# A transformer block on one core: the reciprocal square roots of LayerNorm and q/k norm by one power operation each

## The chip, the core and the metric

The kernel runs on one core of a Trainium2 chip. The metric is the device time of one execution in microseconds (us), the median of several runs. Engines work side by side, each through its own instruction stream in order, and wait for each other by semaphores: TensorE (PE in the rows; PEld is its weight load), VectorE (DVE), ScalarE (ACT), GpSimd (POOL) and SyncE (SP), which only starts transfers here.

## The reference

One block of a conditioned transformer, 8 sequences (batches) of 128 tokens, 256 channels, 16 heads of 16 channels. Cut to what matters:

```python
def _ln(x):
    m = jnp.mean(x, axis=-1, keepdims=True)
    v = jnp.mean((x - m) ** 2, axis=-1, keepdims=True)
    return (x - m) / jnp.sqrt(v + LN_EPS)
...
ada = (jax.nn.silu(cond_BD) @ Wada.T + bada).reshape(Bs, 1, 6, Cx)
gamma1, gamma2, scale1, scale2, shift1, shift2 = [ada[:, :, i, :] for i in range(6)]
...
qn = q / jnp.maximum(jnp.linalg.norm(q, axis=-1, keepdims=True), 1e-12) * sm
kn = k / jnp.maximum(jnp.linalg.norm(k, axis=-1, keepdims=True), 1e-12)
scores = jnp.einsum('bhqd,bhkd->bhqk', qn, kn) + attn_bias
p = jax.nn.softmax(scores, axis=-1)
...
x = x + attn(_ln(x) * (scale1 + 1.0) + shift1) * gamma1
h = _gelu_tanh((_ln(x) * (scale2 + 1.0) + shift2) @ Wfc1.T + bfc1)
x = x + (h @ Wfc2.T + bfc2) * gamma2
```

Three places need a reciprocal square root per token: LayerNorm 1 and LayerNorm 2 (one value each) and the norm of q and k (32 values, one per head of q and of k).

## The kernel before

Work goes batch by batch: 128 tokens on 128 partitions. Eight batches run as a software pipeline. `plan()` sorts named steps by times written out by hand into one list, `SCHEDULE`, and every engine walks that list and does its own part of each step; so the order on each engine is fixed, and a step that waits holds up all that stands behind it on its engine. A batch has four units of attention (4 heads each) with the steps scores, max, exp, flip_p, p_hi, p_lo, values, o.

The steps that the prediction follows, for a batch `i`:

- `stats1` (for two batches at once): VectorE takes mean and variance (L550, L553), adds epsilon into `ln_a` (L556) and writes a first guess of the root into `rstd` by integer arithmetic on the bits (`rsqrt_guess`, L525). GpSimd refines it by three Newton rounds of four instructions (`rsqrt_steps`, L340 to L343).
- `norm1`: GpSimd writes xn (L366). `flip_x`: TensorE transposes it (L685, ps_misc). `modulate1`: ScalarE scales into h1T (L426), which needs the first `ada` matmuls (L699). `qkv`: TensorE (L714, L719), read by VectorE (L576, L581).
- `square` (ScalarE L433), `sums` (VectorE L586, L587, guess L525), `qk_norm` (GpSimd: `rsqrt_steps` on 32 columns, then `scale_h`, L382), `unit` (VectorE multiplies q and k, L591), `stack_hi` (ScalarE L444, L446), `stack_lo` (VectorE L598, L602), `flip_q`, `flip_k` (TensorE L685, ps_qk), `read_q`, `read_k` (ScalarE copies qT L452 and kT L467).
- `v_parts`: GpSimd splits v into three bf16 parts (L372 to L374).
- `stats2`: VectorE as in `stats1`, but for one batch, with `ln_h`, minus half of the argument (L641); GpSimd refines with three rounds of two instructions that take their scalars from columns (`rsqrt_column`, L351, L352). `norm2`: VectorE (L646). `flip_h2`, `modulate2`, `fc1` (TensorE L798, ScalarE L502, and after four tiles GpSimd squares, `u_sq`, L409, and VectorE makes `u_in`, L654), `gelu` (ScalarE u_th L510, VectorE hidT L663), `fc2` (TensorE L811), `out` (VectorE L530 into outT, then a transfer).

On GpSimd and VectorE, `link` puts a semaphore wait between two instructions that depend on each other on the same engine.

Of the kernel before, what the change touches and what calls it, by code (L numbers as in the profile page):

```python
# [25 lines left out]
BF16 = mybir.dt.bfloat16  # L26
I32 = mybir.dt.int32
ALU = mybir.AluOpType
# [3 lines left out]
P = 128  # L32
B, S, C, H = 8, 128, 256, 16
# [11 lines left out]
LN_EPS = 1e-6  # L45
NORM_EPS = 1e-12
LOG_MAX = float(np.log(np.float32(100.0)))
F32_MAX = 3.4e38
RSQRT_MAGIC = 1597463007.0
NEWTON = 3  # L50
GELU_IN = float(np.sqrt(2.0 / np.pi).astype(np.float32))
# [98 lines left out]
def block_kernel(nc: bass.Bass, x_tok, x_T, small, w_ada, w_qkv, w_proj, w_fc1, w_fc2, out):  # L150
    with ExitStack() as ctx:
# [49 lines left out]
        ln_a = sb("ln_a", [P, 2, B])  # L201
        ln_h = sb("ln_h", [P, B])
        ln_t = sb("ln_t", [P, 2, B])
        h1T = sb("h1T", [P, 2, KC, S])
# [3 lines left out]
        qk_y = sb("qk_y", [P, B, 2 * H])  # L208
        qk_t = sb("qk_t", [P, B, 2 * H])
        v_sb = sb("v_sb", [P, 2, H, D])  # L210
# [117 lines left out]
        def _(pool):  # L328
# [7 lines left out]

            def rsqrt_steps(x, y, t):

                for it in range(NEWTON):
                    link(nc.gpsimd.tensor_tensor(t, y, y, ALU.mult))  # L340
                    link(nc.gpsimd.tensor_tensor(t, t, x, ALU.mult))
                    link(nc.gpsimd.tensor_scalar(t, t, -0.5, 1.5, ALU.mult, ALU.add))
                    last = nc.gpsimd.tensor_tensor(y, y, t, ALU.mult)  # L343
                    if it < NEWTON - 1:
                        link(last)
                return last

            def rsqrt_column(x_half, y, t):

                for it in range(NEWTON):  # L350
                    link(nc.gpsimd.tensor_scalar(t, y, y, x_half, ALU.mult, ALU.mult))  # L351
                    last = nc.gpsimd.tensor_scalar(y, t, 1.5, y, ALU.add, ALU.mult)  # L352
                    if it < NEWTON - 1:
                        link(last)
                return last

            nc.gpsimd.memset(v3[:, :, :, 3 * D:VW], 1.0).then_inc(ones_set, 1)

            for step, i in SCHEDULE:
                if step == "stats1":  # L360
                    pool.wait_ge(stats1, i + 1)
                    b = slice(2 * i, 2 * i + 2)
                    link(rsqrt_steps(ln_a[:, 0, b], rstd[:, 0, b], ln_t[:, 0, b]))
                elif step == "norm1":
# [11 lines left out]
                elif step == "qk_norm":  # L376

                    pool.wait_ge(ss_done, i + 1)
                    if i == 0:
                        pool.wait_ge(scale_done, 1)  # L380
                    link(rsqrt_steps(ss[:, i], qk_y[:, i], qk_t[:, i]))
                    nc.gpsimd.tensor_tensor(qk_y[:, i, 0:H], qk_y[:, i, 0:H], scale_h[:], ALU.mult).then_inc(qk_rs, 1)  # L382
# [9 lines left out]
                elif step == "read_x1":  # L392

                    pool.wait_ge(x1_done, i + 1)
                    for m in range(KC):
                        last = nc.gpsimd.tensor_scalar(xT[:, m, cols(i)], x1T[:, m, cols(i)], g2b[:, m, i:i + 1],
                                                       None, ALU.add)
                    last.then_inc(xg2, 1)
                elif step == "stats2":
                    pool.wait_ge(stats2, i + 1)  # L400
                    b = slice(i, i + 1)
                    rsqrt_column(ln_h[:, b], rstd[:, 1, b], ln_t[:, 1, b]).then_inc(rstd2, 1)
                elif step == "fc1" and i[1] % GT == GT - 1:
# [110 lines left out]
        def _(dve):  # L514
# [7 lines left out]

            def rsqrt_guess(y, x):

                return nc.vector.tensor_scalar(y.bitcast(I32), x.bitcast(I32), -0.5, RSQRT_MAGIC, ALU.mult, ALU.add)  # L525

            def store_gated(b, dst, src, gate, plus):
# [18 lines left out]
            for step, i in SCHEDULE:  # L546
                if step == "stats1":
# [7 lines left out]
                    b = slice(2 * i, 2 * i + 2)  # L555
                    link(nc.vector.tensor_scalar(ln_a[:, 0, b], mv[:, 0, b, 1], LN_EPS, None, ALU.add))  # L556
                    rsqrt_guess(rstd[:, 0, b], ln_a[:, 0, b]).then_inc(stats1, 1)
                elif step == "ada":

# [305 lines left out]
```

## Time and profile before

| | |
|---|---|
| time, median of 3 runs | 230.01 us (229.78 to 232.08) |
| span of the profiled execution, first to last instruction | 229.4 us |
| mean granted TensorE clock | 0.881 |
| busy share of the span | PE 75%, DVE 66%, ACT 57%, POOL 56% |
| chain of work that ended last, share by engine | PE 42%, POOL 17%, ACT 13%, issue 12%, DVE 12%, DMA 2% |

The median is 0.6 us above the span of the profiled execution. The chain of work is followed back from the last instruction, at each step to what released it; "issue" is time in which an engine waited for nothing that the profile shows. TensorE's clock has two levels here, 1.2 and 2.4 GHz; the granted clock is 0.50 at the lower one.

### The profile page before, as it was taken

Reading aid. Unit: us, or ns where it says so; the run is one execution under the profiler, and the core shown is the slowest. Engines: PE = TensorE matmul, PEld = TensorE weight load, DVE = VectorE, ACT = ScalarE, POOL = GpSimd, SP = SyncE. Lnnn points to the kernel's source line nnn. Section 1 sums busy time; section 2 is a strip of 40 time slices with the busy share of each in tenths; the row PEclk is TensorE's granted clock in tenths of the full one; section 3 lists DMA queues with packets and bytes.
Section 4 is the critical chain, followed back from the end, with each engine's and each line's share of the span. In section 5 each row is a group of like instructions: output and inputs, shape, how many; then the busy total and the mean of one; then the engine's idle time right before and its main releaser. Section 6 shows DMA issues by size and latency. Waiting matters only on the chain.

```text
span 229.4 us, 4455 instructions
## 1 busy us (share of the span) xinstructions
PE 172.2 (75%) x1392; PEld 141.7 (62%) x1392; DVE 150.7 (66%) x550; ACT 129.8 (57%) x339; POOL 127.6 (56%) x285
## 2 busy tenths in 40 slices
PE   0569545757786788679979988997897789973954
PEld 0636524335464467559957975996786668962953
DVE  2255635376977977888798788978877876563051
ACT  2022234553657659938784895788579478631330
POOL 1485886056478666778477848747604744155110
PEclk9999855575599599999988997999799999998899
DMA  6996000000000000000000000000000000000000
GB/s 141 420 420 281 1 0 1 3 0 0 1 0 3 0 1 3 0 0 3 3 27 0 0 26 0 3 1 24 3 0 26 0 0 4 24 3 23 0 23 23
DMA packets 3926, 8.56 MB, mean 37 GB/s; under 512 B 320, under 2 KB 2368, under 8 KB 3392
## 3 DMA queue, kind: packets, MB, share of 16 engines
q1 hardware_dynamic: 3904, 8.29, 10.0%
q8 instruction: 11, 0.18, 0.3%
q14 instruction: 11, 0.09, 0.1%
HBM read 7.24 MB, written 1.05 MB: 36 GB/s over the span
## 4 chain that ended last, share of the span: by engine, by line
PE 42%; POOL 17%; ACT 13%; issue 12%; DVE 12%; DMA 2%; POOLq 0%; SPq 0%; DVEq 0%; ACTq 0%
PE ps_f L811 8%; PE ps_qk L714 8%; PE ps_u L685 7%; ACT e L460 5%; PE ps_f1a L798 3%; PE ps_f1b L798 3%; POOL u_sq L409 3%; PE ps_f1a L775 2%; PE ps_misc L685 2%; PE ps_u L740 2%; DMA xn<-x_tok_dram 2%; PE ps_misc L719 2%; DVE pT_lo L616 2%; POOL xn L366 2%; POOL ln_t L351 2%
## 5 line engine op out<-in xcount | busy, mean ns | idle before, releaser
L811 PE MATMUL ps_f<-hidT,wfc 128*128 128x128 f32 x256 | 39.4, 287 | 3.3 <-DVE hidT L663 3.3
L811 PEld LDWEIGHTS ps_f<-hidT,wfc 128*128 128x128 f32 x256 | 34.5, 200 | 4.4 <-DVE hidT L663 3.8
L610 DVE CUSTOM_DVE_ANT_0 ps_u<-ps_u,sm 128x128 f32<-128x128 f32 x128 | 33.2, 322 | 5.2 <-PE ps_u L740 5.1
L460 ACT ACTIVATE e<-ps_u,nmax 128x128 f32<-128x128 f32 x128 | 36.6, 381 | 0.0
L409 POOL TENSOR_TENSOR u_sq<-u 128x512 f32<-128x512 f32 x16 | 16.6, 1039 | 34.1 <-ACT u L502 34.1
L473 ACT CAST pT_hi<-ps_u 128x512 f16<-128x512 f32 x32 | 18.8, 588 | 19.2 <-PE ps_u L685 19.1
L685 PE MATMUL ps_u<-sm,e 128*128 128x128 f32 x128 | 23.9, 316 | 7.5 <-ACT e L460 7.2
L616 DVE TENSOR_TENSOR pT_lo<-ps_u,pT_hi 128x512 f16<-128x512 f32 x32 | 22.0, 687 | 6.4 <-ACT pT_hi L473 5.8
L740 PE MATMUL ps_u<-kT,qT 64*128 64x128 f16 x128 | 13.6, 232 | 15.7 <-DVE pT_lo L616 12.6
L714 PE MATMUL ps_qk<-wqkv,h1T 128*128 128x512 f32 x32 | 24.1, 900 | 0.0
L654 DVE SCALAR_TENSOR_TENSOR u_in<-u_sq,u 128x512 f32<-128x512 f32 x16 | 11.9, 741 | 18.2 <-POOL u_sq L409 18.2
L351 POOL TENSOR_SCALAR ln_t<-rstd,ln_h 128x1 f32<-128x1 f32 x24 | 15.6, 651 | 12.5 <-DVE rstd L525 10.9
L685 PEld LDWEIGHTS ps_u<-sm,e 128*128 128x128 f32 x128 | 15.5, 157 | 9.8 <-ACT e L460 9.3
L740 PEld LDWEIGHTS ps_u<-kT,qT 64*128 64x128 f16 x128 | 8.0, 99 | 21.9 <-issue 20.5
L798 PE MATMUL ps_f1a<-h2T,wfc 128*128 128x128 f32 x128 | 20.9, 287 | 0.5 <-ACT h2T L492 0.4
L798 PE MATMUL ps_f1b<-h2T,wfc 128*128 128x128 f32 x128 | 21.2, 290 | 0.1
L433 ACT ACTIVATE qk_sq<-qk 128x512 f32<-128x512 f32 x8 | 5.0, 630 | 25.6 <-DVE qk L576 25.6
L798 PEld LDWEIGHTS ps_f1b<-h2T,wfc 128*128 128x128 f32 x128 | 17.9, 202 | 0.7 <-issue 0.3
L610 DVE DVE_READ_ACCUMULATOR2_ANT nmax<- 128x1 f32 x128 | 18.0, 141 | 0.0
L798 PEld LDWEIGHTS ps_f1a<-h2T,wfc 128*128 128x128 f32 x128 | 17.2, 196 | 1.3 <-ACT h2T L492 0.5
L502 ACT ACTIVATE u<-ps_f1a,sm 128x128 f32<-128x128 f32 x32 | 12.0, 376 | 8.3 <-PE ps_f1a L798 8.1
L685 PE MATMUL ps_qk<-ident,stack 128*128 128x128 f16 x128 | 11.5, 242 | 6.2 <-DVE stack L598 5.0
(93 smaller groups left out, 391.7 us busy)
## 6 DMA issues: line engine op xcount, KB each, us to landing
wfc<-w_fc_dram SPq DMA_DIRECT2D x2, 1024.0 KB, 14.6
xn<-x_tok_dram SPq DMA_DIRECT2D x4, 256.0 KB, 8.0
wada<-w_ada_dram SPq DMA_DIRECT2D x1, 1024.0 KB, 9.9
xT<-x_T_dram SPq DMA_DIRECT2D x1, 1024.0 KB, 11.6
out_dram<-outT SPq DMA_DIRECT2D x8, 128.0 KB, 2.2
wqkv<-w_qkv_dram SPq DMA_DIRECT2D x1, 768.0 KB, 7.8
wada<-w_ada_dram SPq DMA_DIRECT2D x1, 512.0 KB, 6.3
sm<-small_dram SPq DMA_DIRECT2D x1, 412.0 KB, 3.3
```

Of the source, the lines that this page charges most:

```text
L351: link(nc.gpsimd.tensor_scalar(t, y, y, x_half, ALU.mult, ALU.mult))
L409: nc.gpsimd.tensor_tensor(u_sq[:, n % 2], u[:, n % 4], u[:, n % 4], ALU.mult).then_inc(sq2_done, 1)
L460: last = nc.scalar.activation(e[:, i % 2, h], ps_u[i % 2][:, h * S:(h + 1) * S], ACT.Exp, scale=-1.0, bias=nmax[:, i % 2, h:h + 1])
L473: nc.scalar.copy(pT_hi[:, i % 2], ps_u[i % 2][:, :].rearrange("p (h s) -> p h s", h=UH)).then_inc(p_hi, 1)
L502: nc.scalar.activation(u[:, n % 4, m % GT], ps_f1[m % 2][:, 0:S], ACT.Identity, bias=bfc1[:, m:m + 1]).then_inc(u_done, 1)
L610: last = nc.vector.tensor_tensor_reduce(out=sc, in0=sc, in1=mask, scale=-1.0, scalar=F32_MAX, op0=ALU.add, op1=ALU.min, accum_out=nmax[:, ...
L616: nc.vector.tensor_tensor(pT_lo[:, i % 2], ps_u[i % 2][:, :].rearrange("p (h s) -> p h s", h=UH), pT_hi[:, i % 2], ALU.subtract).then_inc( ...
L685: return nc.tensor.matmul(dst, src, idn, is_transpose=True)
L714: last = nc.tensor.matmul(ps_qk[:, :], h1T[:, i % 2, k], wqkv[:, k, 0:2 * C], start=(k == 0), stop=(k == KC - 1))
L740: last = nc.tensor.matmul(ps_u[i % 2][:, n * S:(n + 1) * S], qT[rows, b % 4, h // 2], kT[rows, b % 4, h // 2], start=True, stop=True)
L798: last = nc.tensor.matmul(ps_f1[m % 2][:, 0:S], wfc1[:, k, m * P:(m + 1) * P], h2T[:, b % 2, k], start=(k == 0), stop=(k == KC - 1))
L811: last = nc.tensor.matmul(ps_f2[:, c * S:(c + 1) * S], wfc2[:, m, c * P:(c + 1) * P], hidT[:, b % 2, m], start=(m == 0 and c == 0), stop=( ...
```

## The change

Each reciprocal square root becomes one GpSimd instruction, `x ** -0.5`, a `tensor_tensor` with the operation `pow` whose second operand is a tile filled with -0.5 once at the start. The guess on VectorE, the Newton rounds on GpSimd, `ln_h` and the temporary tiles go. The schedule and everything else stay as they are.

```diff
+            def rsqrt(y, x, n):
+
+                return nc.gpsimd.tensor_tensor(y, x, power[:, 0:n], ALU.pow)
+
+            link(nc.gpsimd.memset(power[:], -0.5))
             nc.gpsimd.memset(v3[:, :, :, 3 * D:VW], 1.0).then_inc(ones_set, 1)
...
                 if step == "stats1":
                     pool.wait_ge(stats1, i + 1)
                     b = slice(2 * i, 2 * i + 2)
-                    link(rsqrt_steps(ln_a[:, 0, b], rstd[:, 0, b], ln_t[:, 0, b]))
+                    link(rsqrt(rstd[:, 0, b], ln_a[:, 0, b], 2))
...
                     pool.wait_ge(ss_done, i + 1)
                     if i == 0:
                         pool.wait_ge(scale_done, 1)
-                    link(rsqrt_steps(ss[:, i], qk_y[:, i], qk_t[:, i]))
+                    link(rsqrt(qk_y[:, i], ss[:, i], 2 * H))
...
                 elif step == "stats2":
                     pool.wait_ge(stats2, i + 1)
                     b = slice(i, i + 1)
-                    rsqrt_column(ln_h[:, b], rstd[:, 1, b], ln_t[:, 1, b]).then_inc(rstd2, 1)
+                    rsqrt(rstd[:, 1, b], ln_a[:, 1, b], 1).then_inc(rstd2, 1)
...
-                    link(nc.vector.tensor_scalar(ln_a[:, 0, b], mv[:, 0, b, 1], LN_EPS, None, ALU.add))
-                    rsqrt_guess(rstd[:, 0, b], ln_a[:, 0, b]).then_inc(stats1, 1)
+                    nc.vector.tensor_scalar(ln_a[:, 0, b], mv[:, 0, b, 1], LN_EPS, None, ALU.add).then_inc(stats1, 1)
...
-                    link(nc.vector.tensor_scalar(ss[:, i], ss[:, i], NORM_EPS * NORM_EPS, None, ALU.max))
-                    rsqrt_guess(qk_y[:, i], ss[:, i]).then_inc(ss_done, 1)
+                    nc.vector.tensor_scalar(ss[:, i], ss[:, i], NORM_EPS * NORM_EPS, None, ALU.max).then_inc(ss_done, 1)
...
-                    nc.vector.tensor_scalar(ln_h[:, i:i + 1], mv[:, 1, i, 1:2], LN_EPS, -0.5, ALU.add, ALU.mult)
-                    link(nc.vector.tensor_scalar(ln_a[:, 1, i:i + 1], mv[:, 1, i, 1:2], LN_EPS, None, ALU.add))
-                    rsqrt_guess(rstd[:, 1, i:i + 1], ln_a[:, 1, i:i + 1]).then_inc(stats2, 1)
+                    nc.vector.tensor_scalar(ln_a[:, 1, i:i + 1], mv[:, 1, i, 1:2], LN_EPS, None, ALU.add
+                                            ).then_inc(stats2, 1)
```

GpSimd goes from 268 to 96 rows of program, VectorE from 526 to 498; no other instruction changes its place in its queue.

## Rows read from the trace of the kernel before

**Rows 1.** Timeline, 7 to 14 us: start, duration, engine, line, instruction, idle before.
```profile
7.93 0.17 DVE L525 TENSOR_SCALAR rstd<-ln_a 128x2 int32<-128x2 int32 x1
...
8.05 3.55 PE L699 MATMUL ps_f<-silu,wada 128*128 128x8 f32 x16 [8.05 <-DMA wada<-w_ada_dram]
8.18 0.19 POOL L340 TENSOR_TENSOR ln_t<-rstd 128x2 f32<-128x2 f32 x1 [7.07 <-DVE rstd L525]
...
11.53 2.43 POOL L366 TENSOR_SCALAR xn<-xn,mv,rstd 128x256 f32<-128x256 f32 x2
...
12.81 0.69 PE L685 MATMUL ps_misc<-sm,xn 128*128 128x128 f32 x2 [1.21 <-POOL xn L366]
```

**Rows 2.** Timeline, 21 to 40 us, q and k of batches 0 and 1.
```profile
21.60 0.24 POOL L340 TENSOR_TENSOR qk_t<-qk_y 128x32 f32<-128x32 f32 x1 [1.12 <-issue]
...
22.40 3.63 PE L699 MATMUL ps_f1a<-silu,wada 128*128 128x8 f32 x32
...
23.85 0.18 DVE L587 TENSOR_SCALAR ss<-ss 128x32 f32<-128x32 f32 x1
...
25.76 1.13 DVE L591 TENSOR_TENSOR qk<-qk,qk_y 128x512 f32<-128x512 f32 x1 [1.51 <-POOL qk_y L382]
...
28.83 0.68 POOL L340 TENSOR_TENSOR qk_t<-qk_y 128x32 f32<-128x32 f32 x1
...
31.68 1.01 ACT L467 COPY kT<-ps_qk 128x1024 f16<-128x1024 f16 x1 [1.19 <-PE ps_qk L685]
...
33.38 1.14 DVE L591 TENSOR_TENSOR qk<-qk,qk_y 128x512 f32<-128x512 f32 x1 [3.96 <-POOL qk_y L382]
...
34.55 0.62 ACT L444 CAST stack<-qk 128x512 f16<-128x512 f32 x1 [1.86 <-DVE qk L591]
...
37.09 1.01 ACT L452 COPY qT<-ps_qk 128x1024 f16<-128x1024 f16 x1 [1.41 <-PE ps_qk L685]
...
38.68 1.06 PE L685 MATMUL ps_qk<-ident,stack 128*128 128x128 f16 x8
```

**Rows 3.** Timeline, 95 to 133 us, three batches of the middle.
```profile
95.76 1.92 POOL L351 TENSOR_SCALAR ln_t<-rstd,ln_h 128x1 f32<-128x1 f32 x1 [0.72 <-DVE rstd L525]
...
97.75 1.98 PE L714 MATMUL ps_qk<-wqkv,h1T 128*128 128x512 f32 x4
...
98.00 0.44 ACT L502 ACTIVATE u<-ps_f1b,sm 128x128 f32<-128x128 f32 x1
...
99.63 1.04 POOL L409 TENSOR_TENSOR u_sq<-u 128x512 f32<-128x512 f32 x1
...
100.70 0.85 DVE L654 SCALAR_TENSOR_TENSOR u_in<-u_sq,u 128x512 f32<-128x512 f32 x1 [0.60 <-POOL u_sq L409]
...
101.48 0.68 DVE L576 TENSOR_TENSOR qk<-ps_qk,bias_qk 128x512 f32<-128x512 f32 x1
...
118.99 3.37 PE L714 MATMUL ps_qk<-wqkv,h1T 128*128 128x512 f32 x4
...
131.72 0.22 POOL L382 TENSOR_TENSOR qk_y<-qk_y,scale_h 128x16 f32<-128x16 f32 x1
...
132.23 0.68 DVE L591 TENSOR_TENSOR qk<-qk,qk_y 128x512 f32<-128x512 f32 x1
```

**Rows 4.** Timeline, 207 to 211 us, LayerNorm 2 of the last batch.
```profile
207.30 0.71 POOL L351 TENSOR_SCALAR ln_t<-rstd,ln_h 128x1 f32<-128x1 f32 x1 [3.12 <-DVE rstd L525]
207.71 0.60 DVE L530 SCALAR_TENSOR_TENSOR outT<-ps_f,g2h,xT 128x128 f32<-128x128 f32 x2
...
210.03 0.45 DVE L646 TENSOR_SCALAR x1n<-x1n,mv,rstd 128x256 f32<-128x256 f32 x1 [1.72 <-POOL rstd L352]
210.53 0.56 PE L685 MATMUL ps_misc<-sm,x1n 128*128 128x128 f32 x2 [3.97 <-DVE x1n L646]
```

**Rows 5.** Two stretches of the tail: length, busy time by engine, PEclk, DMA, GB/s.
```profile
210.00:212.00 2.00, 1.47 (x8) 1.47 (x9) 0.45 (x1) 0.80 (x2) 1.20 (x2) 0.68 0.01 3
...
220.00:222.20 2.20, 0.00 (x0) 0.00 (x0) 1.79 (x5) 0.63 (x1) 0.37 (x1) 1.00 0.00 0
```

More of the change, by code:

```diff
@@ L26 @@
 BF16 = mybir.dt.bfloat16
-I32 = mybir.dt.int32
 ALU = mybir.AluOpType
@@ L48 @@
 F32_MAX = 3.4e38
-RSQRT_MAGIC = 1597463007.0
-NEWTON = 3
 GELU_IN = float(np.sqrt(2.0 / np.pi).astype(np.float32))
@@ L201, in block_kernel @@
         ln_a = sb("ln_a", [P, 2, B])
-        ln_h = sb("ln_h", [P, B])
-        ln_t = sb("ln_t", [P, 2, B])
+        power = sb("power", [P, 2 * H])
         h1T = sb("h1T", [P, 2, KC, S])
@@ L208, in block_kernel @@
         qk_y = sb("qk_y", [P, B, 2 * H])
-        qk_t = sb("qk_t", [P, B, 2 * H])
         v_sb = sb("v_sb", [P, 2, H, D])
@@ L335, in link @@
                 pool.wait_ge(pool_step, count[0])
[L337 to L355, printed above, removed]
+            def rsqrt(y, x, n):
+                return nc.gpsimd.tensor_tensor(y, x, power[:, 0:n], ALU.pow)
+            link(nc.gpsimd.memset(power[:], -0.5))
             nc.gpsimd.memset(v3[:, :, :, 3 * D:VW], 1.0).then_inc(ones_set, 1)
@@ L521, in link @@
                 dve.wait_ge(dve_step, count[0])
-            def rsqrt_guess(y, x):
-                return nc.vector.tensor_scalar(y.bitcast(I32), x.bitcast(I32), -0.5, RSQRT_MAGIC, ALU.mult, ALU.add)
             def store_gated(b, dst, src, gate, plus):
```

## The prediction

> **What bounds the kernel now.** I read the page's chain of work first: TensorE has 42% of it, and GpSimd (POOL in the rows) 17%, although GpSimd is busy for little more than half of the span (both in the table above). So its work is on the path in some places and hidden in others; an average says nothing, and I went through the timeline stage by stage.
>
> *The start, 8 to 43 us.* The pipeline is nearly empty, so every latency is exposed. The first Newton chain runs from 8.18 to 11.5 and the first normalisation waits for it [rows 1]. The norm of q and k of batch 0 runs from 21.60 to 25.7 and VectorE's `unit` step waits for it; that of batch 1 is queued behind batch 0's v split, starts at 28.83, and holds `unit` back to 33.38, after a wait of 3.96 [rows 2].
>
> *The middle, 92 to 160 us.* Four batches are in the pipe. `unit` starts at 132.23 while its norm was ready at 131.94 [rows 3]: the norm is just in time, and nobody waits for it. What still shows is the second `u_sq` of a batch: its input is there at 98.44, it starts only at 99.63 behind the Newton column, and `u_in` waits 0.60 for it; the read of q and k follows at 101.48 [rows 3].
>
> *The tail, from 206 us.* One batch is left. VectorE's norm2 waits 1.72 us for the Newton column, TensorE 3.97 us for norm2 [rows 4], and the idle stretch is followed by TensorE at its lower clock level, 0.68 on average over 210 to 212, where 0.50 would be 1.2 GHz and 1.00 is 2.4 GHz [rows 5].
>
> **The change, part by part.**
>
> *What it removes.* A q/k norm loses 12 small GpSimd instructions. With the hop after each one and the scaling that stays they take 4.1 us, from 21.60 to 25.7 [rows 2]; without the scaling 3.9. A LayerNorm-1 pair loses a chain of 3.3 us, 8.18 to 11.53 [rows 1]. A LayerNorm-2 column loses six instructions and takes 2.7 us in the tail [rows 4] and up to 3.9 us in the middle (95.76 to 99.63), where the first one alone takes 1.92 us while VectorE is streaming [rows 3]. VectorE loses one guess each time, 0.17 us for that of the start [rows 1], and `ln_h` in LayerNorm 2: some 0.4 us per batch by the same duration, of which I count only what falls in a wait.
>
> *What it adds.* One power instruction each: P1 or P2 on one or two columns, P32 on 32. The trace has no power. From below it is bounded by a multiply of the same shape, the 0.24 us at 21.60 [rows 2]. From above I see no bound but the chain it replaces, 3.9 us, and if it is worked lane by lane, more. The multiply of 32 columns costs 240 ns, that of two columns at 8.18 190 ns [rows 1], so a column costs nearly 2 ns and the fixed part 190 ns. A power is a logarithm, a product and an exponential; if I take 25 such steps for a column, without the fixed part repeated, P32 is 0.19 + 32 x 25 x 0.002 = 1.8 us and P1, P2 about 0.3 us. The number of steps is my choice; the row it stands nearest to is the multiply, since one dispatch and no hop is paid. Range for P32: 0.25 to 5 us.
>
> The added `memset` of the exponents runs before any data has landed, next to one that is there now, and costs nothing.
>
> *Start.* The power of LayerNorm 1 begins at about 8.0 (no guess), xn of batch 0 ends at 8.0 + P2 + 1.3, and the transpose cannot start before TensorE has done the first ada matmuls at 11.60 [rows 1]. So for any P2 up to 2.3 us it starts at 11.6 rather than 12.81: 1.2 us gained, the rest is covered by those matmuls. From here everything is 1.2 earlier. The sums of batch 0 are ready at 20.1 (21.6 less 1.2 and the guess), the norm at 20.4 + P32. `unit` of batch 0 stands on VectorE behind the sums of batch 1, which end at 24.03 - 1.2 = 22.9, give or take the hop to the power [rows 2]; with P32 up to 2.5 us that is what ends last, and 25.76 becomes 22.9. Next VectorE waits for the second ada matmuls, whose end goes from 26.03 to 24.8, so the copy of kT of batch 0 starts 2.1 earlier, at 29.6, and ends at 30.6. Batch 1: GpSimd splits v until 20.4 + P32 + 3.2, then P32 + 0.3 more, which is 27.5 with P32 = 1.8. ScalarE's stack copy of batch 1 stands behind that kT copy, so it starts at 30.6 instead of 34.55: 3.9 gained; it, and no longer GpSimd, ends last as long as 23.9 + 2 P32 + 1.1 is under 30.6, P32 under 2.8. The copy of qT then starts at 33.1 instead of 37.09, which frees the bank at 34.1; the transposes of k of batch 1, until now held to 38.68 by the batch-2 transpose ahead of them (which waits for xn, now ready at 28.4 + 2 P32 = 32.0), start at 34.1 [rows 2]. **The start gives 4.6 us**, for P32 up to 2.4 us.
>
> *Batches 2 to 4.* `unit` gets up to 1.4 us earlier three times, but what follows it on ScalarE is in a full queue of exponentials and copies; I count 0.3 us in all.
>
> *Middle.* `u_sq` starts at about 98.5 rather than 99.63, `u_in` no longer waits, and ends after pT_lo at about 100.8; the read of q and k gains 101.48 - 100.8 = 0.7 us where the qkv matmuls are long done. In the next three batches they take up to 3.4 us, as at 118.99, instead of the 2.0 at 97.75, at the lower clock, and end just before that read, so only 0.2 each. 0.7 + 3 x 0.2 = **1.3 us**. The power of LayerNorm 2 will be stretched by VectorE as the first Newton instruction is, to 1.9 us; it is covered, since `u_sq` isn't ready before.
>
> *Batches 5 and 6.* One wait of `u_in` and two guesses less, most of it in the shadow of TensorE: 0.3 us.
>
> *Tail.* The variance is ready 0.25 us before Newton's start at 207.30; the power, with the stretch of 0.71 that the first instruction has there, ends near 207.9. VectorE is busy until 207.71 + 0.60 = 208.3, or 208.1 without guess and `ln_h`. So norm2 starts at 208.1, not 210.03: **1.9 us**, and P1 may be up to 1.0 us. TensorE's idle stretch falls from 3.97 to about 2.0 us. In 220 to 222.2 it idles all through and the clock stays at 1.00, where before 210 to 212 it fell [rows 5]. If it stays up now, the matmuls of 210.7 to 214.3, 3.6 us at half clock, take 1.8 less, some of it hidden: up to 1.6 us more. It is an even chance, and I take 0.8.
>
> *Sum.* 4.6 + 0.3 + 1.3 + 0.3 + 1.9 + 0.8 = 9.2 us. The profiled span is 229.4, the median of the runs 230.0, so 0.6 lie around the span: 229.4 - 9.2 + 0.6 = 220.8, **221 us**.
>
> Two rules of the Trainium skill speak against so small a power. GPSIMD Engine Reference, section 7, Performance pitfalls for Q7 kernels, says that a dependent fp32 chain costs 4 cycles per step. With my 25 steps as one unoverlapped chain per column that would be 32 x 25 x 4 cycles at the 1.2 GHz that the skill gives GpSimd (Trainium Kernel Development and Optimization, NeuronCore Architecture), 2.7 us as an estimate; the sum would shrink by under 1 us, to about 222. No row of before shows a chain inside one instruction. Its section 2.1, Instruction dispatch, says that the first call of a freshly loaded kernel pays about 6 us that no instruction shows; Newton's first instruction at 8.18 shows nothing of the kind, 0.19 us. That is the third rival below.
>
> **The rivals.**
>
> *1. The power takes about as long as the rounds, P32 = 3 to 5 us.* For: it must be as exact as three rounds, and nothing in the trace times it. Against: eleven dispatches and hops less. At P32 = 4 the start gives 1.2 plus a few tenths (`unit` of batch 0 at 24.4, 1.3 early, batch 1 held by GpSimd), the middle and the tail stay, since they rest on P1: 1.5 + 3.1 = 4.6 us, **225.5 us**. Chance 0.15.
>
> *2. Slower: the power of 32 columns is long, lane by lane.* Place: `unit` on VectorE, an in-order queue with the maxima and pT_lo of the current batch behind it. In the middle the norm is ready 0.3 us before it is used [rows 3], so with P32 above 3.9 + 0.3 + 0.2 of guess, some 4.4 us, every further microsecond is a wait per batch. Price at P32 = 8: 3.6 x 6 batches = 22, and 5 at the start in batches 0 and 1, less 3 of tail and middle: 230 + 24 = **254 us**; even out at P32 near 5.5. Against: the 12 instructions of 32 columns that a norm has now are no slower per column than wide ones, so nothing that GpSimd does here goes lane by lane. Chance 0.14.
>
> *3. The first power pays for bringing its code in.* Place: 8.0 us, cover 2.3 us. The part above the cover goes straight into the start; if it is as long as the wait that the first Newton chain makes once more (3.3 us) plus the cover, 3.3 us are lost: 220.8 + 3.3 = **224 us**. Against: both kernels have the same configuration instruction ahead of the first GpSimd arithmetic. Chance 0.06.
>
> *4. The clock takes it back.* TensorE's lower level follows on idle stretches; with work moved, one more qkv stage could fall to it (3.4 instead of 2.0 us each, in two or three batches), and the tail's 0.8 is not had: **225.5 us**. Chance 0.07.
>
> **How the numbers follow.** The forecast has 0.58. Its own range is 218.5 to 223.5: P32 from 0.25 to 2.8 and the clock of the tail either way. With rivals 1, 3 and 4 the range is 217.5 to 227; rival 2 and what lies below are left out. Change by over 1% (2.3 us) is about what a measurement of this kernel can tell: faster 0.79 (forecast, nearly all of rivals 1, 3, 4), same 0.06, slower 0.15.
>
> **What would show it.** In the changed profile: a power of 128x32 under 2.5 us and one of 128x1 under 1; the batch-0 transpose at 11.6; `unit` at 22.9 and about 27.5; the k transposes of batch 1 at 34.1; a distance of about 20.8 us between batches; norm2 of the last batch right behind outT without a wait, and the clock of the stretch after it. I am wrong if GpSimd's power is long, or if the start's gain is taken back at the first slow qkv matmuls.

## The result and the profile after

The change made the kernel no faster: 232.71 us, median of 20 runs (231.0 to 234.1), against 230.85 for the kernel before on the same chip, also 20 runs. The ratio is 1.0078, 95% interval 1.0051 to 1.0106: a small loss, under the 1% named in the prediction, where 221 us were forecast. The profiled execution has a span of 232.1 us (229.4 before), 2.7 more; that execution took 233.93 us, 1.2 above the median, so the spans overstate the loss of 1.9 us in the medians.

The cause is the first row of GpSimd's instructions by shape (busy us and mean ns of one; then idle time before them), with the two other powers:

```profile
L334 POOL TENSOR_TENSOR qk_y<-ss,power 128x32 f32<-128x32 f32 x8 | 44.1, 5509 | 5.1 <-issue 5.1
...
L334 POOL TENSOR_TENSOR rstd<-ln_a,power 128x1 f32<-128x1 f32 x8 | 6.2, 773 | 12.1 <-DVE ln_a L615 12.1
...
L334 POOL TENSOR_TENSOR rstd<-ln_a,power 128x2 f32<-128x2 f32 x4 | 3.2, 809 | 12.8 <-DVE ln_a L532 12.8
```

One power of 32 columns takes 5.5 us on average; the prediction put 1.8 there, with a range of 0.25 to 5, and the twelve Newton instructions with their hops took 3.9. GpSimd has 114 instructions in place of 285 and is as busy as before, 126 us against 128. In the chain of work its share went up from 17% to 23%, and one line has half of that:

```profile
PE 37%; POOL 23%; DVE 14%; issue 14%; ACT 7%; DMA 3%; POOLq 0%; SPq 0%; DVEq 0%; ACTq 0%
POOL qk_y L334 12%; PE ps_f L784 9%; PE ps_u L658 5%; PE ps_qk L687 5%; PE ps_f1a L771 3%; PE ps_f1b L771 3%; DMA wada<-w_ada_dram 3%; DVE ps_u L584 3%; PE ps_misc L658 2%; POOL xn L346 2%; POOL v L353 2%; PE ps_f1a L748 2%; ACT e L440 2%; POOL v L354 2%; PE ps_u L713 2%
```

The start, timeline 8 to 12 us (start, duration, engine, line, instruction, idle before). The rows answer to [rows 1]:

```profile
8.12 0.73 POOL L334 TENSOR_TENSOR rstd<-ln_a,power 128x2 f32<-128x2 f32 x1 [6.83 <-DVE ln_a L532]
...
8.21 3.55 PE L672 MATMUL ps_f<-silu,wada 128*128 128x8 f32 x16 [8.21 <-DMA wada<-w_ada_dram]
...
8.96 2.43 POOL L346 TENSOR_SCALAR xn<-xn,mv,rstd 128x256 f32<-128x256 f32 x2
...
11.62 0.67 PE L658 MATMUL ps_misc<-sm,xn 128*128 128x128 f32 x2
```

So far all is as forecast: the chain of 3.3 us is one instruction of 0.73, and the transpose starts at 11.62, with no wait shown, right behind the `ada` matmuls (12.81 before). Then come q and k of batches 0 and 1, which answer to [rows 2]:

```profile
20.39 5.43 POOL L334 TENSOR_TENSOR qk_y<-ss,power 128x32 f32<-128x32 f32 x1 [5.07 <-issue]
...
26.15 1.13 DVE L565 TENSOR_TENSOR qk<-qk,qk_y 128x512 f32<-128x512 f32 x1 [3.12 <-POOL qk_y L362]
...
29.23 5.90 POOL L334 TENSOR_TENSOR qk_y<-ss,power 128x32 f32<-128x32 f32 x1
...
32.07 1.01 ACT L447 COPY kT<-ps_qk 128x1024 f16<-128x1024 f16 x1 [1.19 <-PE ps_qk L658]
...
35.46 1.14 DVE L565 TENSOR_TENSOR qk<-qk,qk_y 128x512 f32<-128x512 f32 x1 [5.65 <-POOL qk_y L362]
36.63 0.62 ACT L424 CAST stack<-qk 128x512 f16<-128x512 f32 x1 [3.54 <-DVE qk L565]
...
40.75 0.74 PE L658 MATMUL ps_qk<-ident,stack 128*128 128x128 f16 x5
```

The two norms stand one behind the other on GpSimd, so their excess adds up: `unit` waits 3.12 and 5.65 us instead of 1.51 and 3.96. The 1.2 us gained at 11.62 are gone at the first `unit` (26.15, was 25.76), and the k transposes of batch 1 start at 40.75 (38.68 before, 34.1 forecast).

The middle, timeline 118 to 128 us, which answers to [rows 3]:

```profile
118.12 0.22 POOL L362 TENSOR_TENSOR qk_y<-qk_y,scale_h 128x16 f32<-128x16 f32 x1
118.38 0.69 DVE L565 TENSOR_TENSOR qk<-qk,qk_y 128x512 f32<-128x512 f32 x1 [1.32 <-POOL qk_y L362]
...
122.56 0.58 POOL L334 TENSOR_TENSOR rstd<-ln_a,power 128x1 f32<-128x1 f32 x1 [0.95 <-DVE ln_a L615]
124.61 1.98 PE L687 MATMUL ps_qk<-wqkv,h1T 128*128 128x512 f32 x4
125.38 1.04 POOL L389 TENSOR_TENSOR u_sq<-u 128x512 f32<-128x512 f32 x1 [2.23 <-ACT u L482]
...
127.09 0.67 DVE L627 SCALAR_TENSOR_TENSOR u_in<-u_sq,u 128x512 f32<-128x512 f32 x1
127.69 0.68 DVE L551 TENSOR_TENSOR qk<-ps_qk,bias_qk 128x512 f32<-128x512 f32 x1
```

`unit` now waits 1.32 us for the norm. But `u_sq` waits for its input and no longer for a Newton column, `u_in` waits for nothing, and the four qkv matmuls take 1.98 us, not 3.37 as at 118.99 before. The distance between batches is 20.40 us, 21.06 before. One batch of this stage by engine, first before, then after (length, busy time of PE, PEld, DVE, ACT and POOL, granted clock, DMA):

```profile
113.40:134.40 21.00, 19.37 (x170) 16.03 (x169) 17.40 (x65) 15.48 (x43) 14.95 (x29) 0.92 0.03 8
```

```profile
119.20:139.60 20.40, 18.08 (x170) 15.45 (x169) 16.92 (x64) 15.45 (x43) 14.86 (x14) 1.00 0.03 8
```

The tail, timeline 213 to 217 us, and two stretches of it, which answer to [rows 4, 5]:

```profile
213.37 0.94 POOL L334 TENSOR_TENSOR rstd<-ln_a,power 128x1 f32<-128x1 f32 x1 [2.85 <-DVE ln_a L615]
213.80 0.60 DVE L506 SCALAR_TENSOR_TENSOR outT<-ps_f,g2h,xT 128x128 f32<-128x128 f32 x2
...
214.34 0.46 DVE L619 TENSOR_SCALAR x1n<-x1n,mv,rstd 128x256 f32<-128x256 f32 x1
...
214.87 0.44 PE L658 MATMUL ps_misc<-sm,x1n 128*128 128x128 f32 x2 [1.96 <-DVE x1n L619]
...
215.14 1.50 PE L784 MATMUL ps_f<-hidT,wfc 128*128 128x128 f32 x12
```

```profile
212.00:214.00 2.00, 0.91 (x9) 0.71 (x7) 1.48 (x5) 0.90 (x2) 0.63 (x1) 1.00 0.00 0
214.00:216.00 2.00, 1.14 (x10) 1.14 (x11) 0.81 (x3) 0.66 (x2) 1.53 (x3) 1.00 0.18 52
```

norm2 stands right behind outT without a wait, TensorE idles 1.96 us instead of 3.97, and the clock stays at 1.00, the level of 2.4 GHz.

The difference of the two spans can be laid out between landmarks, events that both timelines have. Before and after: k transposes of batch 1 (38.68, 40.75); an `u_sq` of the middle (113.36, 119.17) and the one two batches later (155.48, 159.97); an `u_sq` ahead of the tail (198.10, 204.45); the last one (219.33, 222.04). The columns on the right are the same differences to the kernel before for four kernels of the next section. Each column is one execution, rounded row by row; executions of the kernel before spread over 3 us (228.91 to 232.17).

| stretch | forecast | after | e1 | e3, 8 col. | e3, 16 col. | e2 |
|---|---|---|---|---|---|---|
| start, to the k transposes of batch 1 | -4.6 | +2.1 | -2.1 | -4.7 | -2.7 | +3.4 |
| to the first of these `u_sq` | -0.3 | +3.7 | -1.6 | -0.6 | -1.6 | +6.5 |
| middle, to the second | -1.3 | -1.3 | -1.3 | -1.3 | -1.3 | +0.1 |
| last full batches, to the third | -0.3 | +1.9 | +1.9 | +1.9 | +1.9 | +1.6 |
| tail, to the last | -2.7 | -3.6 | -3.6 | -3.6 | -3.6 | -0.2 |
| span | -9.2 | +2.7 | -6.8 | -8.3 | -7.3 | +11.4 |

### The profile page after: what moved, and what is told of

The parts are those of the page before. It is cut to its first block, busy times and chain, and to the rows that moved or that the text cites. A ratio compares the mean times of both kernels' runs of the same rounds, so it can differ in the third digit from the quotient of the medians.

```text
span 232.1 us, 4256 instructions
## 1 busy us (share of the span) xinstructions
PE 168.9 (73%) x1392; PEld 139.6 (60%) x1392; DVE 147.1 (63%) x522; ACT 130.1 (56%) x339; POOL 126.2 (54%) x114
## 4 chain that ended last, share of the span: by engine, by line
PE 37%; POOL 23%; DVE 14%; issue 14%; ACT 7%; DMA 3%; POOLq 0%; SPq 0%; DVEq 0%; ACTq 0%
POOL qk_y L334 12%; PE ps_f L784 9%; PE ps_u L658 5%; PE ps_qk L687 5%; PE ps_f1a L771 3%; PE ps_f1b L771 3%; DMA wada<-w_ada_dram 3%; DVE ps_u L584 3%; PE ps_misc L658 2%; POOL xn L346 2%; POOL v L353 2%; PE ps_f1a L748 2%; ACT e L440 2%; POOL v L354 2%; PE ps_u L713 2%
## 5 line engine op out<-in xcount | busy, mean ns | idle before, releaser
L334 POOL TENSOR_TENSOR qk_y<-ss,power 128x32 f32<-128x32 f32 x8 | 44.1, 5509 | 5.1 <-issue 5.1
L784 PE MATMUL ps_f<-hidT,wfc 128*128 128x128 f32 x256 | 38.1, 280 | 3.3 <-DVE hidT L636 3.3
L784 PEld LDWEIGHTS ps_f<-hidT,wfc 128*128 128x128 f32 x256 | 33.3, 194 | 4.4 <-DVE hidT L636 3.8
L584 DVE CUSTOM_DVE_ANT_0 ps_u<-ps_u,sm 128x128 f32<-128x128 f32 x128 | 33.1, 318 | 4.2 <-PE ps_u L713 4.1
L658 PE MATMUL ps_u<-sm,e 128*128 128x128 f32 x128 | 23.9, 317 | 6.4 <-ACT e L440 6.0
L334 POOL TENSOR_TENSOR rstd<-ln_a,power 128x1 f32<-128x1 f32 (+1 forms) x12 | 9.4, 785 | 24.9 <-DVE ln_a L532 12.8
L687 PE MATMUL ps_qk<-wqkv,h1T 128*128 128x512 f32 x32 | 21.7, 814 | 0.0
L771 PE MATMUL ps_f1b<-h2T,wfc 128*128 128x128 f32 x128 | 20.0, 279 | 0.1
L565 DVE TENSOR_TENSOR qk<-qk,qk_y 128x512 f32<-128x512 f32 x8 | 7.2, 905 | 19.9 <-POOL qk_y L362 19.8
L627 DVE SCALAR_TENSOR_TENSOR u_in<-u_sq,u 128x512 f32<-128x512 f32 x16 | 11.0, 688 | 11.2 <-POOL u_sq L389 11.2
L352 POOL TENSOR_TENSOR v_mid<-v_sb,v 128x256 f32<-128x256 f32 x8 | 5.3, 667 | 23.1 <-ACT v L418 23.1
L584 DVE DVE_READ_ACCUMULATOR2_ANT nmax<- 128x1 f32 x128 | 17.6, 137 | 0.0
```

Of the source, the lines that this page charges most:

```text
L334: return nc.gpsimd.tensor_tensor(y, x, power[:, 0:n], ALU.pow)
L584: last = nc.vector.tensor_tensor_reduce(out=sc, in0=sc, in1=mask, scale=-1.0, scalar=F32_MAX, op0=ALU.add, op1=ALU.min, accum_out=nmax[:, ...
L627: nc.vector.scalar_tensor_tensor(out=u_in[:, n % 2], in0=u_sq[:, n % 2], scalar=1.0 / GELU_CUBE, in1=u[:, n % 4], op0=ALU.add, op1=ALU.mul ...
L658: return nc.tensor.matmul(dst, src, idn, is_transpose=True)
L687: last = nc.tensor.matmul(ps_qk[:, :], h1T[:, i % 2, k], wqkv[:, k, 0:2 * C], start=(k == 0), stop=(k == KC - 1))
L771: last = nc.tensor.matmul(ps_f1[m % 2][:, 0:S], wfc1[:, k, m * P:(m + 1) * P], h2T[:, b % 2, k], start=(k == 0), stop=(k == KC - 1))
```

## The experiments

Three theories stood at the outset. The first: the power of 32 columns alone is what failed, since it is dearer than twelve instructions, and all else in the forecast holds. The second: the powers of the LayerNorms gain less than forecast. The third (the price rule of rival 2): a norm over 4.4 us costs a wait in every batch, in the middle as well.

**e1, the power in the LayerNorms alone.** Taken back for q and k:

```diff
-                    link(rsqrt(qk_y[:, i], ss[:, i], 2 * H))
+                    link(rsqrt_steps(ss[:, i], qk_y[:, i], qk_t[:, i]))
...
-                    nc.vector.tensor_scalar(ss[:, i], ss[:, i], NORM_EPS * NORM_EPS, None, ALU.max).then_inc(ss_done, 1)
+                    link(nc.vector.tensor_scalar(ss[:, i], ss[:, i], NORM_EPS * NORM_EPS, None, ALU.max))
+                    rsqrt_guess(qk_y[:, i], ss[:, i]).then_inc(ss_done, 1)
```

> Powers in both LayerNorms (1 and 2 columns), Newton rounds kept for q and k. Theory A (the power of 32 columns, 5.46 us against 3.9 us of rounds, is the whole of the loss, and everything that rests on the short powers came as forecast): 1.2 us at the start, some 0.7 us in each middle period, 3.4 us in the tail, together 6 to 7 us under before, 224 to 225 us. Theory B (the shorter period of the middle, 20.4 instead of 21.06 us, is owed to TensorE's clock and comes and goes with the phase of the batches, not with the short powers): only start and tail, 226 to 227 us, and a period of 21.06 us.

Measured: 225.29 us, ratio 0.9772 (0.9728 to 0.9816). The LayerNorm half alone is worth 5.2 us, and the table shows where: start, middle and tail. The time lies just above Theory A's 224 to 225; the distance between batches, 20.40 us in the middle (89.26 to 109.66 and on), is Theory A's and not the 21.06 of Theory B. The first theory stands: what lies on the powers of one and two columns is there.

**e2, the power for q and k alone**, Newton rounds in both LayerNorms:

```diff
-                    link(rsqrt(rstd[:, 0, b], ln_a[:, 0, b], 2))
+                    link(rsqrt_steps(ln_a[:, 0, b], rstd[:, 0, b], ln_t[:, 0, b]))
...
-                    rsqrt(rstd[:, 1, b], ln_a[:, 1, b], 1).then_inc(rstd2, 1)
+                    rsqrt_column(ln_h[:, b], rstd[:, 1, b], ln_t[:, 1, b]).then_inc(rstd2, 1)
```

> Power for q and k alone (32 columns), Newton rounds kept in both LayerNorms. Theory A: the cost of the long power without what the short ones give back: 1.5 us more per norm, two of them at the start (3.6 us by batch 2) and up to 2.4 us more by batch 4, so 237 to 239 us. Theory B: the norm's deadline is loose and VectorE's saved guess pays for it; under 234 us.

Measured: 242.98 us, ratio 1.0537 (1.0487 to 1.0586), a loss of 12.5 us. Neither theory has it: Theory A said 237 to 239, Theory B under 234. The halves don't add: -5.2 and +12.5 would be +7.3, the whole change is +1.9. With the long power and the Newton columns in one queue, both are on the chain of work: from one `u_sq` to that of the next batch, 99.40 to 123.26, `unit` waits for the long norm at the beginning, and the Newton column then holds the second `u_sq` back to 107.95. The distance is 23.9 us, where the kernel after has 21.27 (97.90 to 119.17). Part of it is the clock, 0.93 here and 1.00 there; how the rest of the 12.5 us divides is not shown.

```profile
99.40:123.30 23.90, 19.46 (x169) 16.88 (x168) 19.41 (x71) 15.75 (x42) 17.71 (x20) 0.93 0.00 1
123.30:144.30 21.00, 18.01 (x169) 15.37 (x168) 16.29 (x56) 15.40 (x43) 17.57 (x18) 1.00 0.03 8
```

The second of these stretches tells something of the middle: at a granted clock of 1.00 a batch with Newton columns still takes 21.0 us. The kernel before says the same, 21.05 us from 92.31 to 113.36 at 1.00:

```profile
92.31:113.36 21.05, 18.08 (x171) 15.47 (x170) 17.34 (x67) 15.45 (x43) 15.00 (x30) 1.00 0.01 2
```

So the 20.40 of the kernel after come from the shorter column and not from the clock.

**e3, a short power.** The whole change, but only 8 of the 32 columns go through the power; 0.5 is written into the other 24, so the kernel leaves out the norm of those heads:

```diff
-                    link(rsqrt(qk_y[:, i], ss[:, i], 2 * H))
+                    nc.gpsimd.tensor_scalar(qk_y[:, i, 8:2 * H], ss[:, i, 8:2 * H], 0.0, 0.5, ALU.mult, ALU.add)
+                    link(rsqrt(qk_y[:, i, 0:8], ss[:, i, 0:8], 8))
```

> The changed kernel, with the power on 8 of the 32 columns of q and k and the constant 0.5 written into the other 24, so that part of the computation is left out. Theory A (duration 0.4 + 0.16 per column, so 1.7 us here, which is the length that the forecast took for 32 columns): the forecast's schedule is then tested with its own duration; k transposes of batch 1 at about 34.3 us, and 221 to 222 us in all. Theory B (the start's gain would have been lost on the way, at the slow qkv matmuls, whatever the power costs): 224 us or more.

Measured: 222.75 us, ratio 0.9651 (0.9613 to 0.9690), 0.75 above Theory A's 221 to 222 and below Theory B's 224. Its timeline of the start:

```profile
25.12 1.70 POOL L334 TENSOR_TENSOR qk_y<-ss,power 128x8 f32<-128x8 f32 x1
...
27.16 1.14 DVE L566 TENSOR_TENSOR qk<-qk,qk_y 128x512 f32<-128x512 f32 x1 [0.48 <-POOL qk_y L363]
...
34.02 1.01 PE L659 MATMUL ps_qk<-ident,stack 128*128 128x128 f16 x8 [0.77 <-ACT qT L433]
```

This is the change with the duration that it assumed (1.9 us for power and write together). The k transposes start at 34.02, forecast 34.1; `unit` starts at 22.82 and 27.16, forecast 22.9 and 27.5. The start gives 4.7 us of the 4.6 forecast, and the span is 8.3 shorter where 9.2 were forecast (the median 7.8).

**e5, the price by itself.** Eight powers of 1 to 128 columns, each waiting for the one before, behind GpSimd's last `u_sq`, and two multiplies:

```diff
+            for n in (1, 2, 4, 8, 16, 32, 64, 128):
+                link(nc.gpsimd.tensor_tensor(pr_y[:, 0:n], pr_x[:, 0:n], pr_e[:, 0:n], ALU.pow))
+            link(nc.gpsimd.tensor_tensor(pr_y[:, 0:32], pr_x[:, 0:32], pr_e[:, 0:32], ALU.mult))
+            link(nc.gpsimd.tensor_tensor(pr_y[:, 0:128], pr_x[:, 0:128], pr_e[:, 0:128], ALU.mult))
```

> The changed kernel, with ten more GpSimd instructions after its last useful one: powers of 1, 2, 4, 8, 16, 32, 64 and 128 columns of constant data, and a multiply of 32 and of 128. They are read one by one in the trace. Theory A: every column costs the same, 0.41 us + 0.158 us per column as from 0.57 us (1 column) and 5.46 us (32 columns). Theory B: the 5.46 us come from a block that is worked in full whatever is in it (a step in the series), or from contention with VectorE, and 32 columns alone at the end take clearly less.

Instructions of GpSimd by shape (the time of this kernel, 268.25 us, holds the added chain):

```profile
L395 POOL TENSOR_TENSOR pr_y<-pr_x,pr_e 128x128 f32<-128x128 f32 x1 | 20.8, 20779 | 0.1
...
L395 POOL TENSOR_TENSOR pr_y<-pr_x,pr_e 128x32 f32<-128x32 f32 x1 | 5.4, 5426 | 0.1
...
L395 POOL TENSOR_TENSOR pr_y<-pr_x,pr_e 128x16 f32<-128x16 f32 x1 | 2.9, 2900 | 0.1
...
L395 POOL TENSOR_TENSOR pr_y<-pr_x,pr_e 128x8 f32<-128x8 f32 x1 | 1.6, 1637 | 0.1
...
L395 POOL TENSOR_TENSOR pr_y<-pr_x,pr_e 128x1 f32<-128x1 f32 x1 | 0.6, 567 | 0.0
L397 POOL TENSOR_TENSOR pr_y<-pr_x,pr_e 128x128 f32<-128x128 f32 x1 | 0.5, 454 | 0.1
L396 POOL TENSOR_TENSOR pr_y<-pr_x,pr_e 128x32 f32<-128x32 f32 x1 | 0.3, 252 | 0.1
```

From 32 to 128 columns the power grows by 15.35 us, 0.160 per column, and 16 to 32 gives 0.158. The multiplies grow by 0.20 us over the same 96 columns, 2.1 ns each. So a column of the power costs as much as some 76 columns of a multiply; the prediction took 25. Theory A (0.41 us and 0.158 per column) holds within 0.3 us from 1 to 128 columns, the largest relative miss at 4 columns: 1.33 us for 1.04, not explained here. With 32 columns as long at the idle end of the kernel as inside it, a wait for VectorE isn't what makes the power long. All operands were 3.0 and -0.5 here, and the 32 columns took 5.43 us, as much as with the kernel's own data (5.43 at 20.39): these two show no dependence on the values.

**e3 again, with 16 columns** (0.5 in the other 16):

> The whole change with its q/k power on 16 of the 32 columns, 0.5 written into the other 16 (so half of the q and k heads are scaled wrongly). One power of 16 columns took 2.90 us in the run that measured powers by themselves, with the write of the others some 3.1 us in place of 4.0 of the Newton rounds and 5.5 of the whole power. Theory A (the price of the power of the columns is all that separates the change from its forecast): between the 222.75 of 8 columns (1.9 us) and 232.7 of 32 columns (5.5), by the straight line 226.1; k transposes of batch 1 at 34.0 + 2 x 1.2 = 36.5. Theory B (a norm under Newton's 4.0 us costs nothing, only what lies above it does): within 1 us of 222.75, and the loss all between 16 and 32 columns.

Measured: 222.76 us, ratio 0.9646 (0.9601 to 0.9690), the same as with 8. The k transposes start at 36.02, 2.0 later than with 8 columns, and its profiled span is 1.0 longer; the medians show none of it, with intervals of about 1 us each. So the time isn't a straight line of the norm's length. With 1.9 us (8 columns) it is 222.75, with 3.2 (16 columns, 2.98 and the write 0.26) 222.76, with Newton's 3.9 (e1) 225.29, with 5.5 (all columns) 232.71. The straight line of Theory A, 226.1, is excluded; its k transposes (36.5) came at 36.02. Theory B holds in part: below 3.2 no gain is seen (with the intervals, at most some 1.3 us), from 3.2 to 3.9 a microsecond costs some 3.6, from 3.9 to 5.5 some 4.6. These slopes are estimates from medians, and e1 has the guess on VectorE besides.

**Where the long power costs.** Three kernels on the base of e1 have it in some batches only; `i < 2`, `2 <= i < 5` and `i >= 5`:

```diff
-                    link(rsqrt_steps(ss[:, i], qk_y[:, i], qk_t[:, i]))
+                    link(rsqrt(qk_y[:, i], ss[:, i], 2 * H) if i >= 5 else rsqrt_steps(ss[:, i], qk_y[:, i], qk_t[:, i]))
```

> Powers in the LayerNorms, and the long power for q and k in batches 0 and 1 only (the guess on VectorE stays). Theory A (the loss arises while the pipeline fills, one longer norm after the other): 2 x 1.6 us later by batch 2, kept to the end, 228.5 us. Theory B (a later start is made up in the fuller pipe): 226 us or less. The rest of the 7.4 us between the LayerNorm powers alone and the full change must then come from batches 2 to 4.

> The power in the LayerNorms, and in the q/k norm of batches 2, 3 and 4 alone (5.46 us each in place of 4.0); batches 0, 1 and 5 to 7 keep the Newton rounds. From the version with Newton rounds everywhere (225.3) to the whole change (232.7) there are 7.4 us: 3.4 were found in batches 0 and 1 and 0.4 in batches 5 to 7. Theory A (the long norm is paid while the pipeline is short of clock and of lead, up to about 100 us, and each place pays by itself): the remaining 3.6 us show here, 228.5 to 229.5, and the batch-5 square of q/k starts some 3 us later than the 89 to 109 of the version with Newton rounds. Theory B (the losses feed on each other: batches 2 to 4 lose only because batches 0 and 1 have already made everything late): this kernel is within 1 us of 225.3.

> Powers in the LayerNorms, and the long power for q and k in batches 5, 6 and 7 only (the guess on VectorE stays, and its result is overwritten). Theory A (with the middle in a period of 20.4 us, VectorE and TensorE set the pace and a norm that is 1.5 us longer is absorbed): the same as the LayerNorm powers alone, 225.3 us within 1. Theory B, the forecast's own rule (beyond 4.4 us each further microsecond is a wait per batch): 1 us and more for each of three batches, 228 us or more.

| power of 32 columns in batches | median, us | ratio to before (interval) | over e1 |
|---|---|---|---|
| none (e1) | 225.29 | 0.9772 (0.9728 to 0.9816) | |
| 0 and 1 | 228.68 | 0.9919 (0.9881 to 0.9957) | 3.4 |
| 2 to 4 | 230.04 | 0.9963 (0.9931 to 0.9996) | 4.8 |
| 5 to 7 | 225.65 | 0.9796 (0.9748 to 0.9844) | 0.4 |
| all (the change) | 232.71 | 1.0078 (1.0051 to 1.0106) | 7.4 |

All three went as Theory A said, batches 2 to 4 half a microsecond past its 228.5 to 229.5. The parts sum to 8.6 where the whole is 7.4; with some 1 us of uncertainty on each that is no contradiction. By the norm's own excess of 1.6 us (5.5 less 3.9), two batches have 3.2 and three have 4.8: up to batch 4 it is paid in full, from batch 5 on hardly, both within that uncertainty. In batches 2 to 4 the norm stands behind the v split and the xn of a later batch on GpSimd, and `unit` has no lead. The timeline of that kernel:

```profile
51.33 5.46 POOL L349 TENSOR_TENSOR qk_y<-ss,power 128x32 f32<-128x32 f32 x1
56.87 0.22 POOL L386 TENSOR_TENSOR qk_y<-qk_y,scale_h 128x16 f32<-128x16 f32 x1
57.12 0.69 DVE L594 TENSOR_TENSOR qk<-qk,qk_y 128x512 f32<-128x512 f32 x1 [2.93 <-POOL qk_y L386]
```

In e1 that wait is 1.51 us (batches 2 to 4: 1.51, 1.42, 0.72; here 2.93, 3.09, 2.38), and from v split to v split batches 2 and 3 are 17.12 us apart (45.93, 63.05), here 18.35 (47.75, 66.10). From batch 5 on the same wait is there and costs next to nothing. The timeline of the kernel with the power from batch 5 on:

```profile
104.30 5.47 POOL L349 TENSOR_TENSOR qk_y<-ss,power 128x32 f32<-128x32 f32 x1
109.85 0.22 POOL L386 TENSOR_TENSOR qk_y<-qk_y,scale_h 128x16 f32<-128x16 f32 x1
110.10 0.69 DVE L594 TENSOR_TENSOR qk<-qk,qk_y 128x512 f32<-128x512 f32 x1 [1.35 <-POOL qk_y L386]
```

Its batches stay 20.41 us apart, as without it: VectorE waits 1.35 us at a point where it isn't what sets the distance. The third theory falls for the full pipeline.

**Newton on VectorE where GpSimd is late.** On the base of e1, nine instructions and the scaling on VectorE; first for batches 0 and 1 (e7; batch 0's right behind its sums, batch 1's just ahead of `unit`), then for batch 1 alone (e8, just ahead of `unit`). The lines are those of e8:

```diff
+            def early_norm(i):
+
+                x, y, t = ss[:, i], qk_y[:, i], qk_t[:, i]
+                for it in range(NEWTON):
+                    link(nc.vector.tensor_tensor(t, y, y, ALU.mult))
+                    link(nc.vector.scalar_tensor_tensor(out=t, in0=t, scalar=-0.5, in1=x, op0=ALU.mult, op1=ALU.mult))
+                    link(nc.vector.scalar_tensor_tensor(out=y, in0=t, scalar=1.5, in1=y, op0=ALU.add, op1=ALU.mult))
...
+                    if i in EARLY:
+                        dve.wait_ge(ss_done, i + 1)
+                        early_norm(i)
```

> As the kernel with powers in the LayerNorms alone, and for batches 0 and 1 the Newton rounds of q and k on VectorE, nine instructions there, since VectorE idles in that stretch and GpSimd is needed for v. Theory A: the start gains the 4.6 us of the forecast, the rest as with the LayerNorm powers: 220 to 222 us. Theory B: what VectorE takes up in the start (2 to 2.5 us per norm) delays the reads of q and k of batch 1, and the start gains under 2 us more than the LayerNorm powers alone: 223 us or more.

Measured: 224.62 us, ratio 0.9745 (0.9699 to 0.9792), no different from e1 (Theory B, 223 or more). The rounds of batch 0 (20.31 to 22.9) delay the read of q and k of batch 1 to 22.98, and batch 0's `unit` falls back to 25.67.

> Powers in the LayerNorms, Newton rounds of q and k on GpSimd but for batch 1, whose rounds stand on VectorE right ahead of its unit step, where VectorE waits anyway. Theory A (in the start the norm of batch 1 is late only because it is queued on GpSimd behind the v split of batch 0): k transposes of batch 1 at 34.1 to 34.4 us against 36.6 with the LayerNorm powers alone, all of it kept to the end, 222.5 to 223.5 us. Theory B (moving it off GpSimd only exposes another wait, as with both batches moved): within 1 us of the LayerNorm powers alone, 224.5 us or more.

Measured: 223.66 us (223.24 to 224.09), ratio 0.9701 (0.9666 to 0.9736). Theory A, just past both of its ranges (222.5 to 223.5; transposes 34.1 to 34.4). The interval still touches that of e1. This is the fastest kernel of the study that computes everything, 3.0% under the kernel before and 3.9% under the change. `unit` of batch 1 (a row of its start, and the k transposes) no longer waits for GpSimd:

```profile
30.18 0.69 DVE L608 TENSOR_TENSOR qk<-qk,qk_y 128x512 f32<-128x512 f32 x1
...
34.60 0.69 PE L701 MATMUL ps_qk<-ident,stack 128*128 128x128 f16 x5 [0.77 <-ACT qT L457]
```

They start at 34.60, in e1 at 36.58.

## Why the prediction was wrong

**The step that failed is the size of one term: "I take 25 such steps for a column ... P32 is 0.19 + 32 x 25 x 0.002 = 1.8 us".** It measured 5.43 to 5.90 us, above even the stated range of 0.25 to 5; the number of steps was a choice, and in the prediction's unit, a column of a multiply, it would have had to be near 76. Everything that hung on it went with it: the start (-4.6 forecast, +2.1 measured) and the filling of the pipeline up to the middle (-0.3, +3.7), together 10.7 of the 11.9 us between forecast and measured span. e3 shows that the schedule was read rightly: with the assumed duration put in, start, transposes and `unit` come within 0.4 us of the forecast. P1 and P2 were too small as well (0.57 to 1.02 and 0.70 to 1.08 for 0.3, with a fixed part of some 0.4 us where 0.19 was taken), but stayed inside the covers that they needed: 0.94 under 1.0 in the tail, 0.73 under 2.3 at the start.

**Rival 2 was the case that came, at its edge.** Its break-even of 5.5 us looks close, as the kernel loses 1.9 us at 5.5. But by its own prices it is nearer 5: six batches at 0.6 us above 4.4 are 3.6 us already, more than the 3 that middle and tail give back. And its split is not what came. It counts a wait for every batch above 4.4 us; e9 shows that from batch 5 on the wait costs next to nothing (0.4 us for three batches), and e10 and e11 that in batches 0 to 4 the loss starts from Newton's own 3.9, with no slack seen. Its argument against itself was the fault that led to the low chance: that a multiply adds only 2.1 ns per column says nothing of a power, which adds 160 (e5).

**The middle** gave about the forecast sum, but otherwise: 0.66 us in each of two distances, and 0.2 lost in the one ahead of them (92.31 to 113.36 before, 97.90 to 119.17 after), not 0.7 once and 0.2 after. That the sum agrees is in part luck. The forecast kept the slow qkv matmuls of 3.37 us; they became 1.98 us, since TensorE no longer fell to the lower clock there. By e2 and the kernel before, which have 21.0 and 21.05 at a clock of 1.00, the clock isn't what shortened it; the Newton column ahead of `u_sq` was.

**The last full batches** (forecast as batches 5 and 6) lost 1.9 us where 0.3 of gain was forecast. The same 1.9 is in every kernel with powers in the LayerNorms, whatever the q/k norm does, and 1.6 is in e2, which has none in them. Most of it is where the lower clock fell. The mean is the same in both, 0.96 from the first to the last of these `u_sq` (155.48 to 198.10 before, 159.97 to 204.45 after), and each has one stretch of some 3.4 us at the lower level. Before, it lies at 159.5 to 163.2, where VectorE has the chain of work and TensorE idles part of the time. After, it begins at 169.0, behind a wait of 2.01 us of TensorE for VectorE's pT_lo, and TensorE is busy all through it and has the chain. The same 44 matmul records, behind that wait, before and after:

```profile
163.28:166.95 3.67, 3.67 (x44) 3.56 (x45) 2.93 (x11) 1.69 (x4) 1.82 (x3) 1.00 0.00 0
```

```profile
167.66:172.94 5.28, 5.28 (x44) 5.16 (x45) 2.48 (x11) 2.39 (x4) 0.92 (x1) 0.68 0.00 0
```

That is 1.6 us more, and the distance to the next `u_sq` grew by 1.5 (18.97 to 20.47). In e3 with 8 columns the stretch comes one batch later, again with TensorE busy, and there the distance grows, 15.62 to 17.56; the distance that is now without it is 18.88, close to the 18.97 of before, which suggests that the stretch of before cost next to nothing. So this is rival 4 in kind, the clock taking part of it back, at a place that it didn't name. The other 0.4 us are open; no run moved the stretch on purpose, and with one trace of the kernel before it is not shown that the change put it there.

**The tail** gave 3.6 us, forecast 1.9 for the wait and 0.8 for an even chance on the clock (1.6 if it stays up). The clock stayed up; 1.9 and 1.6 would be 3.5. The 0.8 was the middle of an even chance, so its size was not wrong but undecided.

**Rival 3** is false: the first power, at 8.12, took 0.73 us, as did the next of its shape (13.42). That a freshly loaded kernel pays at its first call (the Trainium skill, GPSIMD Engine Reference, section 2.1, Instruction dispatch) no row here shows; GpSimd's configuration instruction is at 1.0 us, and a cost behind it could lie in the 6.83 us for which GpSimd idles ahead of 8.12.

**The other rule of the Trainium skill** spoke in the right direction and stopped short: by 4 cycles per dependent step (GPSIMD Engine Reference, section 7, Performance pitfalls for Q7 kernels) and 25 steps it gave 2.7 us. As an estimate with the same rule and 1.2 GHz, the 0.160 us per column of e5 are 192 cycles or 48 dependent steps. No run here shows the steps inside the instruction, so the rule may hold; it was my count that made 2.7 of it.

**Around the span** the prediction put 0.6 us, the median less the span of one execution. An execution is 1.8 us longer than its own span (233.93 and 232.1 in the one profiled after), so the term mixes two executions. It cost nothing here: the median after is again 0.6 above the profiled span, and the error of the forecast, 11.9 us, is that of the spans.

## What to carry to other kernels

The power on GpSimd is priced by its columns: it pays where it replaces a chain of small dependent instructions on one or two columns (0.94 us for 2.7 in the tail, 0.73 for 3.3 at the start), and loses on 32 (5.5 for 3.9). If no row of the profile times an instruction and the sum hangs on it, its upper bound belongs in the main case, and the first thing to measure is that instruction at the widths in use. The mean clock of a stretch doesn't tell what the clock costs: the same 3.4 us at the lower level cost next to nothing where VectorE had the chain of work, and 1.5 us where TensorE had it. And here a longer step cost its full length while the pipeline filled: an excess of 3.2 us in batches 0 and 1 and of 4.8 in batches 2 to 4 cost 3.4 and 4.8 us, the same 4.8 in the full pipeline 0.4.

## What the runs showed of the hardware

- The power on GpSimd, fp32, 128 partitions: 0.57 us for 1 column, 0.70 for 2, 1.33 for 4 (128x4 in the same list of e5), 1.64 for 8, 2.90 for 16, 5.43 for 32, 10.5 for 64, 20.8 for 128. A multiply: 0.25 for 32, 0.45 for 128.
- GpSimd's one-column instructions are stretched when they start while VectorE works on 512 columns with both inputs in SBUF (hidT L636, stack L572): the power from 0.57 to between 0.94 and 1.02 us (at 81.66, 102.47, 163.16, 213.37 of the kernel after), Newton's first instruction from 0.34 to 1.92 (95.76 before, with three such instructions in a row). Where VectorE is just as busy but works on PSUM (L584, at 184.42 and 193.87), the power takes 0.58 and 0.57. That one long instruction is hit only once may be a part of the gain in the LayerNorms; no run takes it apart.
- A Newton instruction of 32 columns takes mostly 0.19 us on VectorE with a hop of 0.04 (e7), and 0.25 on GpSimd with one of 0.08.
